# Within-chunk stage of a multi-mode delta-rule attention: rotation after transposing, damping folded into one matmul exponent, keys' rotation sum on VectorE

### What is the reference?

```python
q, k, v = (x @ Wq, x @ Wk, x @ Wv)                        # per head, 64 wide
beta, tg = sigmoid(x @ Wbeta), sigmoid(x @ Wtg)           # per head and mode
angles = pos * exp(omega_log_scale)[head, mode] * inv_freq
qr = l2norm(rotary(q, angles)) * scale                    # rotary: [x1*c + x2*s, -x1*s + x2*c]
kr = l2norm(rotary(k, angles))
g  = log(clip(tg * rho, 1e-6))
def step(S, inp):                                         # per mode, sequence, head
    S = S * exp(g);  kv = k_t @ S
    S = S + outer(k_t, (v_t - kv) * beta);  o_t = q_t @ S
o = sum over modes of softmax(mode_logits) * o_t;  o = (o * sigmoid(x @ Wg)) @ Wo
```

### Which lines change?

The within-chunk stage is rewritten, and the stages beside it with it.

- The projection has the weights (and, for the rotation's other half, the weights with their halves swapped and signed) as the stationary operand, so that keys and queries come out already transposed; 16 products of 128x128 by 64 columns each, for two sequences at once. VectorE multiplies both by transposed tables (operations of 1024 elements from PSUM). The sum of the keys' two products is VectorE's, that of the queries' is GpSimd's, which does nothing else in this stage. Keys in token order, which the next stage needs, come back by TensorE, which adds the two products as it turns them.
- The exponents of all decays of a sequence come from one matmul (`p_d`), ScalarE takes one exponential, and VectorE multiplies the products by it before they are transposed. Only the triangle is transposed to the partitions and back.
- Cumulative sums of the log decays are made by TensorE in `token_scalars`. The values are scaled there by the norm of their key (VectorE, 64 operations of 512 elements in place of as many ScalarE copies), and the queries' norm is applied in the output stage (64 more VectorE operations of 512 elements). The rotation tables are twice as large in memory.

```diff
 # token_scalars
+            def scale_values(i, t):
+                ve.wait_ge(xv_done, i * Q + t + 1)
+                ve.tensor_tensor(by_head(x_v[:, t, :]), by_head(p_e[:, :]), e_v[:, t, :].unsqueeze(2).broadcast_to([P, H, DK]),
+                                 ALU.mult).then_inc(xv_scaled, 1)
...
-                act.activation(row, row, ACT.Sin).then_inc(sines, 1)
+                    act.activation(t_out[p][:, :, :, :], row.unsqueeze(2).broadcast_to([P, 2 * HP, 2, HALF]), ACT.Sin).then_inc(sines[p], 1)
 # within_chunks, TensorE
+            def project(slot, q):
+                weights = w_q if q else w_k
+                rhs = x_r[:, bass.ds(slot, 1), :, :].rearrange("p o b t -> p (o b t)")
+                for x in range(2):
+                    for h in range(H):
+                        last = pe.matmul(p_x[x][:, h, :, :].rearrange("p b t -> p (b t)"),
+                                         weights[:, x, h, :, :].rearrange("p i d -> p (i d)"), rhs, start=True, stop=True)
+                last.then_inc(q_projected if q else k_projected, 1)
+            def project_q(n, grp, slot):
+                wait(first_loaded, grp * 16 + 16)
+                for u in range(2):
+                    wait(k_multiplied[u], n + 1)
+                project(slot, True)
+            def exponents(n, u):
+                wait(d_loaded[u], n * 32 + 32)
+                wait(damped[1 - u], n + u)
+                pe.matmul(p_d[:, :, :].rearrange("p c t -> p (c t)"), d_col[u][:, :], d_row[u][:, :], start=True, stop=True).then_inc(d_done[u], 1)
+            def turn_keys(n, u):
+                wait(k_multiplied[u], n + 1)
+                for half in range(2):
+                    if half:
+                        wait(k_copied[u], n * 2 + 1)
+                    else:
+                        wait(k_copied[1 - u], (n + u) * 2)
+                    for i in range(4):
+                        for x in range(2):
+                            last = pe.matmul(p_t[:, P * i:P * i + P], part[u][x][:, half * 4 + i, :, :].rearrange("p l t -> p (l t)"),
+                                             ident[:, :], start=x == 0, stop=x == 1)
+                    last.then_inc(k_turned[u], 1)
+            def pair(grp, r, chain, more=True):
+                n = grp * PAIRS + r
+                exponents(n, 0)
+                project_q(n, grp, r)
+                exponents(n, 1)
+                turn_keys(n, 0)
+                turn_keys(n, 1)
+                multiply(n, 0)
+                if more:
+                    project_k(n + 1, r + 1)
+                multiply(n, 1)
                 if chain:
-                    chain()
+                    turn_t(grp - 1, r)
 # within_chunks, GpSimd
-                rotate(po, own, q_s, q_rot, q_tmp, q_rotated[p])
+                po.wait_ge(q_multiplied[u], n + 1)
+                po.tensor_tensor(kq_t[u][:, :, :, 1, :].rearrange("p h l t -> p (h l) t"), flat(part[u][0]), flat(part[u][1]),
+                                 ALU.add).then_inc(q_summed[u], 1)
 # within_chunks, VectorE
-                rotate(ve, own, k4, k_rot[p], k_tmp, k_rotated[p])
+            def rotate(u, table, done):
+                for x in range(2):
+                    last = ve.tensor_tensor(part[u][x][:, :, :, :], p_x[x][:, :, u, :].unsqueeze(2).broadcast_to([P, H, LO, C]),
+                                            table[:, x, :, :, :], ALU.mult)
+                last.then_inc(done[u], 1)
+            def rotate_keys(n):
+                ve.wait_ge(k_projected, n + 1)
+                for u in range(2):
+                    ve.wait_ge(q_summed[u], n)
+                    rotate(u, k_tab, k_multiplied)
...
+                    ve.tensor_tensor(kq_t[u][:, :, :, 0, :].rearrange("p h l t -> p (h l) t"), flat(part[u][0]), flat(part[u][1]),
+                                     ALU.add).then_inc(k_summed[u], 1)
+            def rotate_queries(n):
+                ve.wait_ge(q_projected, n + 1)
+                for u in range(2):
+                    ve.wait_ge(k_turned[u], n * 2 + 2)
+                    ve.wait_ge(k_summed[u], n + 1)
+                    rotate(u, q_tab, q_multiplied)
+            def apply_damping(n, b, u):
+                ve.wait_ge(products[u], n + 1)
+                ve.wait_ge(damped[u], n + 1)
+                own = damp[u][:, :, :].rearrange("p (h i) t -> p i h t", i=HI)
+                ve.tensor_tensor(a_form[:, HP * b:HP * b + HP, :].rearrange("p (h i) t -> p i h t", i=HI),
+                                 p_kk[:, :, :, 0, :], own, ALU.mult).then_inc(a_ready[u], 1)
+                ve.wait_ge(p_stored[u], n * 16)
+                ve.tensor_tensor(p_form[u][:, :, :].rearrange("p (h i) t -> p i h t", i=HI),
+                                 p_kk[:, :, :, 1, :], own, ALU.mult).then_inc(p_ready[u], 1)
...
+            def group(grp, chain, more=True):
+                for r in range(PAIRS):
+                    n = grp * PAIRS + r
+                    rotate_keys(n)
+                    if r == 0:
+                        if chain:
+                            start_triangle(grp - 1)
+                    if chain:
+                        solve(grp - 1, SLICES[3 * r])
...
+                    rotate_queries(n)
+                    if chain:
+                        solve(grp - 1, SLICES[3 * r + 1])
+                    apply_damping(n, r * 2, 0)
+                    if chain:
+                        solve(grp - 1, SLICES[3 * r + 2])
+                    apply_damping(n, r * 2 + 1, 1)
+                if more:
+                    scale_tables(grp + 1)
 # output stage, VectorE
+                ve.tensor_tensor(by_head(og[p]), by_head(o_in[p]), own_nq.unsqueeze(2).broadcast_to([P, H, DK]),
+                                 ALU.mult).then_inc(normed[p], 1)
```

More of the change, by code:

```diff
@@ L216, in turn_scalars, with make_values, group @@
                 pe.wait_ge(v_copied, i)
-                for k in range(2):
-                    for t in range(Q):
-                        last = pe.transpose(p_v[k][:, P * t:P * t + P], v[:, t, 2 * k:2 * k + 2, :].rearrange("p k m -> p (k m)"), ident[:, :])
+                for t in range(Q):
+                    own = slice(P * t, P * t + P)
+                    pe.matmul(p_v[0:HM, own], v[:, t, 0, :], tri[:, :], start=True, stop=True)
+                    pe.matmul(p_v[HM:2 * HM, own], v[:, t, 1, :], tri[:, :], start=True, stop=False, tile_position=(0, HM))
+                    last = pe.matmul(p_v[HM:2 * HM, own], v[:, t, 2, :], ident[:, :], start=False, stop=True, tile_position=(0, HM))
                 last.then_inc(v_turned, 1)
-            def group(i, before, after):
+            def make_values(i, parity, t):
+                pe.wait_ge(xv_scaled, i * Q + t)
+                pe.matmul(p_e[:, :], x_t[parity][:, P * t:P * t + P], wv[:, :], start=True, stop=True).then_inc(xv_done, 1)
+            def group(i, parity, before, after):
                 pe.wait_ge(x_copied, i + 1)
@@ L243, in _ @@
             groups(pe, group)
+            for t in range(Q):
+                make_values(B - 1, 1, t)
             turn_scalars(B - 1)
@@ L388, in _ @@
             values(B - 1, setup + (B - 1) * VALUES)
+            for t in range(Q):
+                scale_values(B - 1, t)
         @block.gpsimd
@@ L468, in within_chunks @@
-        p_kk = [ps(f"p_kk{i}", [P, 512]) for i in range(2)]
-        loaded = sem("loaded")
-        x_loaded, tab_loaded, scal_loaded = two("x_loaded"), sem("tab_loaded"), sem("scal_loaded")
-        projected, q_copied, k_rotated, q_rotated = two("projected"), two("q_copied"), two("k_rotated"), two("q_rotated")
-        kt_turned, qt_turned, kt_copied, qt_copied = (two(x) for x in ("kt_turned", "qt_turned", "kt_copied", "qt_copied"))
-        products, products_copied = two("products"), two("products_copied")
@@ L505, in within_chunks @@
-        solved_after = [sum(len(rows) for rows in SLICE_ROWS[:k + 1]) for k in range(GB)]
-        def grouped(eng, turn, chain_slice, last=None, tail=None):
-            for k in range(GB):
-                turn(0, k, first=k == 0)
-            with eng.Fori(1, GROUPS) as grp:
-                for k in range(GB):
-                    turn(grp, k, chain=lambda: chain_slice(grp - 1, k))
-                    if tail and k == 0:
-                        tail(grp - 1)
-            if last:
-                last()
-            for k in range(GB):
-                chain_slice(GROUPS - 1, k)
-                if tail and k == 0:
-                    tail(GROUPS - 1)
+        w_in = sb("w_in", [P, 2, H, DK])
@@ new lines, in within_chunks @@
+        both = sb("both", [P, 2, LO // 2, 2, C])
+        g_own = sb("g_own", [P, P // HI, LO])
+        g_out, d_out = sb("g_out", [P, GB, 3 * HP]), sb("d_out", [P, GB * H * LO])
+        p_x = [ps(f"p_x{x}", [P, H, 2, C]) for x in range(2)]
+        p_kk = ps("p_kk", [P, HI, H, 2, C])
+        p_d, p_t = ps("p_d", [P, HP, C]), ps("p_t", [P, 512])
+        p_c = [ps(f"p_c{i}", [P, 512]) for i in range(2)]
```

(163 more changed lines are left out.)

740 lines of the change are left out of this document (308 added, 432 removed).

### What did one profiled run look like?

The page is one execution under the profiler, slowest core; times in us unless marked ns, Lnnn a source line. Parts: engine busy times, 40 slices in busy tenths (PEclk is TensorE's granted clock), DMA queues, the critical chain, the costliest instruction groups (busy, mean ns, idle before and its releaser), DMA issues. The chain is left out here.

```text
span 9321.9 us, 395978 instructions
## 1 busy us (share of the span) xinstructions
PE 5546.8 (60%) x159637; PEld 4293.9 (46%) x159637; DVE 7190.3 (77%) x8670; ACT 2898.7 (31%) x5296; POOL 4881.2 (52%) x2994
## 2 busy tenths in 40 slices
PE   6554445544545444545544554888888888886380
PEld 3233333333333333333333333777777777774250
DVE  5488989888888888888888896777777777772533
ACT  5534343333434334343343432111111111113120
POOL 4355555555555555555555552555555555550446
PEclk9777676776767667676676766999999999999595
DMA  3333333333333333333333333777777777773010
GB/s 93 130 106 112 105 122 111 115 111 112 118 104 121 111 110 116 107 118 109 117 111 106 121 110 116 228 228 227 226 229 227 227 228 226 228 228 109 17 38 25
DMA packets 934577, 1282.19 MB, mean 138 GB/s; under 512 B 379300, under 2 KB 566080, under 8 KB 901360
## 3 DMA queue, kind: packets, MB, share of 16 engines
q1 hardware_dynamic: 806128, 842.34, 31.0%
q10 hardware_dynamic: 119808, 429.97, 12.0%
q0 software_dynamic: 8192, 2.75, 0.1%
HBM read 671.44 MB, written 617.22 MB: 138 GB/s over the span
## 5 line engine op out<-in xcount | busy, mean ns | idle before, releaser
L764 POOL TENSOR_TENSOR wc_q_rot<-wc_q_s,wc_tab 128x512 f32<-128x512 f32 x512 | 938.7, 1833 | 2338.2 <-ACT wc_q_s L678 2322.9
L607 PE MATMUL wc_p_t<-wc_ident,wc_k_rot 128*128 128x128 f32 x2048 | 466.5, 403 | 1781.4 <-DVE wc_k_rot L770 1781.4
L1198 POOL TENSOR_TENSOR ac_state<-ac_state,ac_decay 128x1024 f32<-128x1024 f32 x512 | 989.2, 1932 | 823.2 <-PE ac_p_h L1064 823.2
L607 PEld LDWEIGHTS wc_p_t<-wc_ident,wc_k_rot 128*128 128x128 f32 x2048 | 368.5, 208 | 1825.3 <-DVE wc_k_rot L770 1825.3
L786 DVE TENSOR_TENSOR wc_ea<-wc_ea,wc_s_tmp 128x120 f32<-128x120 f32 (+14 forms) x960 | 1119.7, 1166 | 33.1
L782 DVE TENSOR_TENSOR wc_s_tmp<-wc_raw,wc_ea 128x120 f32<-128x120 f32 (+14 forms) x960 | 1074.4, 1119 | 27.6
L770 POOL TENSOR_TENSOR wc_q_rot<-wc_q_rot,wc_q_tmp 128x512 f32<-128x512 f32 x512 | 1049.6, 2070 | 20.1
L1064 PE MATMUL ac_p_h<-ac_state,ac_kq_in 64*64 64x64 f32 x32768 | 746.4, 225 | 410.8 <-DVE ac_rest L1225 303.5
L1160 ACT ACTIVATE ac_u<-ac_p_u 128x256 f32<-128x256 f32 x1024 | 392.5, 383 | 1788.8 <-PE ac_p_u L1081 1786.5
L1220 DVE TENSOR_TENSOR ac_p_h<-ac_p_h,ac_g_in 128x512 f32<-128x512 f32 x1024 | 716.4, 700 | 275.4 <-PE ac_p_h L1064 208.5
L766 POOL TENSOR_TENSOR wc_q_tmp<-wc_q_s,wc_tab 128x512 f32<-128x512 f32 x512 | 908.6, 1775 | 0.0
(11 more groups left out here) (240 smaller groups left out, 11186.1 us busy)
## 6 DMA issues: line engine op xcount, KB each, us to landing
qd<-wc_kq_t ACTq DMA_DIRECT2D x256, 1024.0 KB, 4.6
ac_kq_in<-qd SPq DMA_DIRECT2D x1024, 256.0 KB, 3.9
kd<-wc_k_rot ACTq DMA_DIRECT2D x256, 512.0 KB, 2.6
ac_k_in<-kd SPq DMA_DIRECT2D x256, 512.0 KB, 4.2
od<-wc_solved SPq DMA_DIRECT2D x256, 256.0 KB, 2.5
td<-wc_solved SPq DMA_DIRECT2D x1024, 64.0 KB, 2.1
ac_t_in<-td SPq DMA_DIRECT2D x1024, 64.0 KB, 2.9
ac_p_in<-od SPq DMA_DIRECT2D x256, 256.0 KB, 3.9
```

What stands on the lines that cost most here:

```text
L607: last = pe.transpose(p_t[h // 4][:, P * (h % 4):P * (h % 4) + P], k_rot[p][:, h, :, :, :].rearrange("p i x f -> p (i x f)"), ident[:, :])
L764: own.did(eng.tensor_tensor(dst[:, :, :, x, :], src[:, :, x, :].unsqueeze(2).broadcast_to([P, H, HI, HALF]), tab[:, 0, :, :, :], ALU.mult))
L1198: po.tensor_tensor(part, part, decay[p][:, heads, :].rearrange("p h l -> p l h").unsqueeze(3) .broadcast_to([P, LO, 2 * HQ, DK]), ALU.mult ...
```

### How long did it take before?

| what | value |
|---|---|
| median of 3 runs | 9321.0 us (9315.39 to 9330.05) |
| the profiled execution: time, span | 9323.72 us, 9321.9 us |
| VectorE busy | 7190.3 us (77%) |
| TensorE matmul busy | 5546.8 us (60%) |
| GpSimd busy | 4881.2 us (52%) |
| ScalarE busy | 2898.7 us (31%) |
| mean granted TensorE clock | 0.797 of full speed |

### What was expected?

VectorE was taken to set the pace, at about 165 us a group; less work, mostly given back in waits, made about 160 us, gaining 160 us over 32 groups against 50 us elsewhere: 9,220 us, range 8,800 to 9,680 us.

### Faster or slower?

Run time went up by 9.2%.

The changed kernel takes 10177.81 us (10175.4 to 10182.18, 4 runs) against 9323.43 us for the kernel before, measured beside it: a ratio of 1.0917, 95% interval 1.0898 to 1.0936. It is 854 us slower. The profiled execution has a span of 10180.4 us and a mean granted TensorE clock of 0.758.

The account below looks back on a forecast made before the run.

Parts of the forecast that it names:

- VectorE's work: Within-chunk stage: VectorE's work falls to about 120 us a group instead of 143.
- the forecast's own terms: VectorE, per group: five operations go (26 us), cheaper solve (15), multiplications and key sums 46 where 41 stood, dampings add 10.
- the 60 operations of a group that invert the triangle: Solve steps on VectorE: from 1.14 towards 0.85 us each with fewer GpSimd operations, about 15 us a group.
- Waits eating most of the gain: VectorE before rotating queries: 15 us chain, 5 us covered, 7 to 8 us waiting, four times a group.
- The group's end, about 9 us: End of each group, where tables and triangle turn: some 9 us more of waiting.
- The other way out: Keys' turning mostly at half clock: 5 us more a pair, 640 us in all, near 9,850 us; slower had chance 0.39.
- The neighbouring stages, 50 us: Stages beside the within-chunk stage: longer table stores and 128 VectorE operations cost about 50 us.
- the central sum: Whole kernel: groups of about 160 us, 160 us gained in all, neighbouring stages costing about 50 us, giving 9,220 us.

### Why was the prediction wrong?

**The main cause of the slowdown** is one wait that the rewrite put in VectorE's path. The products of keys and of queries use the same buffers, so VectorE may rotate the queries of a pair of sequences only after TensorE has run a chain: it projects the queries, makes an exponent matmul and turns both sequences' keys in four quarters. VectorE stands idle for it 15.8 us in each of the 128 pairs, 2,026 us in all. Giving the queries' products buffers of their own, with all work left as it is, took the kernel from 10,178 to 9,133 us, below the 9,325 us of the kernel before. That is more than the whole loss of 854 us, so the cause is shown, and it is the order that the shared buffers force (with the lower clock that came with it: without it the stage's clock was 0.79, with it 0.66), not the work that the rewrite gives to VectorE.

**VectorE's work: right.** The forecast was 120 us for a group (four pairs; the stage has 32 groups) where 143 stood. It is 117 us, 821 us less over the stage (the forecast's own terms add up to 117: 143, less 26 and 15, plus 5 and 10). Inside that sum one term was off: the 60 operations of a group that invert the triangle were to fall from 1.14 to 0.85 us. The first of each step fell to 0.85, the second only to 1.11, so they average 0.98. The GpSimd sums are fewer but longer, 2.65 us each, and they still hold up VectorE operations; with twice as many sums on GpSimd the second operation grew from 1.12 to 1.32 us.

**Waits eating most of the gain: the right mechanism, mis-sized; this is the step that failed.** The prediction put the chain at 15 us "at full clock", let VectorE's own work cover 5 us of it, and arrived at a wait of 7 to 8 us a pair. The wait is 15.8 us. The 8.3 us too few, times 128, are about 1,060 us, which is more than the whole distance of 958 us between 9,220 us predicted and 10,178 us measured. The pieces were right at full clock: with filling transposes ahead of it the chain ran at full clock in 66 of 88 pairs and took 15.24 us. In the changed kernel it takes 21.9 us on average and 23 us in a pair read whole, whose first 18 us run at half clock: a projection of 7.08 us, exponents of 2.07 us and two quarters of 3.8 us, where full clock gives 3.68, 1.12 and 2.0 us. So about 6.7 us of the missing 8.3 are the clock. Most of the rest, some 1.3 us, is cover: VectorE's own work reaches 3.7 us into the chain on average, not 5, as the slices of the inversion between keys and queries differ in length and one projection in each group begins 4 us late. The amount of work in the chain counts as well: with the keys turned in a quarter of the passes the wait was 9.75 us a pair and the kernel took 9,420 us, at a clock of 0.54 in the steady part.

**The group's end, about 9 us: right.** It is 8.2 us in the steady part of the stage.

**The other way out: named, and too small.** The prediction's rival was just this half clock, with 5 us more a pair and a kernel near 9,850 us. It had been charged only for the turning; the projection and the exponents in front of it run at half clock too, and the cover is shorter. The range ended at 9,680 us, below the time that its own rival gave. The row that the sum rested on, 1500 to 5500 us of the kernel before, had a mean granted clock of 0.70, which between 0.5 and 1 means half clock for more than half of the time; the central sum was made at full clock all the same.

**The neighbouring stages, 50 us: 31 us in sum.** The stage ahead is 42 us longer, the stages behind together 11 us shorter; the output stage among them takes 227 us where it took 232, in spite of its 64 added VectorE operations.

**What stays open.** Forty filling transposes a pair on TensorE raised the clock from 0.66 to 0.82 in the steady part and gave back 384 us. One pair in each group kept half clock in part of its chain; why was not tried. Nor was it tried to fill without delaying the chain, or to have full clock and separate buffers at once.

### What carries over to other kernels?

When two engines share a set of buffers in turns, write down the whole chain between the last read of one user and the first write of the next: here four quarters of turning stood between a projected operand and the engine that wanted it, and 16 KB a partition of extra buffers were worth 1,044 us. Work taken off the busiest engine is worth little while it waits for a chain on another engine: 256 sums of 1.22 us moved from VectorE to GpSimd, 312 us of work, shortened the kernel by 113 us. Price such a chain at the clock that the stage is granted, and make the range reach the time of the rival that the same row supports.

### What did the runs show of the hardware?

Half clock lasted for 18 us of nearly unbroken TensorE work. These are two stretches of the kernel after, the first part of a chain and the part behind it (span, busy time of PE, PEld, DVE, ACT, POOL, then clock, DMA share, GB/s):

```profile
5066.50:5084.70 18.20, 16.55 (x66) 14.37 (x66) 5.84 (x6) 2.02 (x4) 0.00 (x0) 0.52 0.02 3
5084.70:5098.00 13.30, 10.79 (x192) 10.20 (x192) 9.95 (x8) 2.11 (x6) 5.49 (x2) 0.86 0.51 211
```

TensorE shows as busy for 16.55 of 18.2 us and is granted 0.52 of its speed, half clock (1.2 GHz) nearly throughout. Before the stretch it had been idle for 5.6 us. The Trainium skill, "TensorE: Matmul & The Clock Gate", Part 1, says that the throttled state is the default and that activity releases it. With 40 filling transposes a pair the trace agrees in direction: the clock of the steady stretch went from 0.66 to 0.82. In the first stretch above TensorE was kept at half clock all the same; from 5084.7 to 5092.2 us, behind it, the granted clock was 1.00.

The filling also shows that work which nothing needs can shorten a kernel: 40 more transposes a pair and 384 us less. The clock moved the other way too: cutting the turning to a quarter of its passes lowered the granted clock from 0.66 to 0.54.

A GpSimd operation that reads and writes SBUF and a VectorE operation with two SBUF inputs held each other back. In the kernel after, the first operation of a step of the triangle's inversion was running when a GpSimd sum began. It took its usual 1.10 us, and the sum took 3.14 us, where the sum just before it, which met no such operation, had taken 2.35 us. The second operation, of the same 912 elements, began while the sum ran; it took 3.14 us and ended 1.0 us after the sum:

```profile
5091.90 1.10 DVE L951 TENSOR_TENSOR wc_s_tmp<-wc_ea 128x912 f32<-128x912 f32 x1
5092.06 3.14 POOL L890 TENSOR_TENSOR wc_kq_t<-wc_part 128x1024 f32<-128x1024 f32 x1 [3.17 <-DVE wc_part L904]
...
5093.03 3.14 DVE L955 TENSOR_TENSOR wc_ea<-wc_ea,wc_s_tmp 128x912 f32<-128x912 f32 x1
```

The Trainium skill, "SBUF — State Buffer", section "SBUF: two separate sides", calls this an exclusive lock of a port pair that the two engines share, held for a whole instruction. The trace agrees: whichever began first ran at its usual speed and the other waited for its end. So fewer but longer GpSimd operations brought the inversion less than their number promised.
